# Stacked query and key rows ordered dimension-major in a decoder layer

## The chip, the cores and the metric

The kernel runs on one core of one Trainium2 chip, as a single launch. The metric is device time in microseconds (us): three runs of the kernel before took 504.91, 505.18 and 507.63, with a median of 505.18.

## What is computed

One decoder layer for a batch of 8 sequences of 256 tokens with 256 features, in three residual blocks, each on a layer norm without weights. The first is a retention block without softmax, the second attends from the tokens to a context with 16 heads of 16 dimensions, the third is a mixture of 16 experts of which each token takes one.

```python
x = x + retention(layernorm(x), wq1, wk1, wv1, theta)
x = x + cross_attention(layernorm(x), ctx, ctx)      # 16 heads of 16
x = x + experts(layernorm(x), gate_w, w1, w2)        # 16 experts, 160 slots each
# cross_attention, per head h:
q = query @ wq + bq;  k = key @ wk + bk;  v = value @ wv + bv
scores = einsum('bqhd,bkhd->bhqk', q, k) - causal    # a sum over d, 16 numbers
attn = softmax(scores / 16);  out = (attn @ v) @ wo + bo
```

A score is a sum over the 16 dimensions of a head. In which order the terms of that sum stand is free, as long as queries and keys have the same order.

## The kernel before, in words

The 8 sequences are worked on in 4 pairs of 512 tokens. Tokens or features lie on the 128 partitions.

Queries and keys reach the score product as a stack of 16-bit pieces. The projection of 8 heads (a half g of the 16) comes out with 128 rows, ordered by dimension and then head: row d*8+h. Each float32 value is split into three bfloat16 parts (high, middle, low), which stand in `parts[:, which, g, part, :]`: 128 partitions by 512 tokens, 1 KB in a partition. Six products of parts (`COMBOS`) are kept for a score. So a head's stack has 6 * 16 = 96 rows (`KS`): for each of the six combinations c the 16 dimensions d. The stacks are `qst` (in `region_q`) and `kst` (in `region_k`), with 96 partitions, and in a partition, for each of two pairs in turn, 16 heads by 512 tokens. Two more rows, 96 and 97, hold the negated row maxima and ones; these let the second score product come out shifted.

The step from `parts` to the stacks moves data between partitions and is made by DMA: for each pair, for queries and keys, for each g, one copy for each combination (L305 to L308). That is 24 copies a pair and 96 in all. Each reads 128 partitions by 1 KB and writes 16 partitions by 8 KB (8 heads by 1 KB), 128 KB in all. SyncE issues them, one after the other, on one queue; the six of a g wait for the semaphore `split_ok`, which VectorE raises when it has written the low part (L721). Each copy adds 16 to `stack_in[p]`.

TensorE works through a fixed order written out in the code: steps T, twelve to a sequence. In a step it makes a score product (`scores`, L1030 to L1044: a mask product, then two or four products over the stack's 96 rows), the second, shifted score product of an earlier step (`shifted`, L1072 and L1076), a piece of the projection of the next pair (`project`, L1007 to L1018) and pieces of the output projection and the routing (`visit`). At the first score product of a pair it waits for all 24 stacking copies of the pair (L1028). VectorE takes row maxima of each score product (L747, L751); GpSimd and ScalarE do the masks, exponentials and splits. The projection of pair 0 is made in the middle of the retention block (L1161 to L1165), that of pairs 1 to 3 in the steps of the pair before. SyncE's queue also carries, around the stacking copies, the maxima rows (`max_rows`, L313), the next pair's context `cx` (L299) and finished rows (L320). After the last step come the experts.

Of the kernel before, what the change touches and what calls it, by code (L numbers as in the profile page):

```python
# [33 lines left out]
H, DH = 16, 16  # L34
HG = P // DH
# [6 lines left out]
COMBOS = ((0, 0), (0, 1), (1, 0), (1, 1), (0, 2), (2, 0))  # L42
KS = len(COMBOS) * DH
# [17 lines left out]
def decoder_layer(nc, x, ctx_in, wq1, wk1, wv1, theta, wq, bq, wk, bk, wv, bv, wo, bo,  # L61
# [6 lines left out]
    with ExitStack() as stack:  # L68
# [57 lines left out]
        qst = cut([2, H, PT], BF16, KM)  # L126
# [14 lines left out]
        kst = cut([2, H, PT], BF16, KM)  # L141
# [114 lines left out]
        def _(sp):  # L256
# [39 lines left out]
            def project(p, i):  # L296
                if i == 4 and p + 1 < PAIRS:
                    sp.wait_ge(pj_pe, 10 * p + 4)
                    sp.dma_start(cx[:], ctx_v[:, TPP * (p + 1):TPP * (p + 2), :]).then_inc(c_in[p + 1], 16)  # L299
                if 5 <= i <= 8:  # L300
                    which, g = (i - 5) // 2, (i - 5) % 2
                    sp.wait_ge(split_ok, (2 * p + which) * G + g + 1)
                    if i == 5 and p >= 2:
                        sp.wait_ge(st_pe, 3 * NU * 2 * (p - 1))
                    for c, combo in enumerate(COMBOS):  # L305
                        dst = (qst, kst)[which][c * DH:(c + 1) * DH, p % 2, g * HG:(g + 1) * HG, :]
                        sp.dma_start(dst, parts[:, which, g, combo[which], :]  # L307
                                     ).then_inc(stack_in[p], 16)  # L308

# [13 lines left out]
            for i in range(10):  # L323
                project(0, i)
            sp.wait_ge(o1_pe, NT)
            load_w(0)
            for T in STEPS:
                for b, v in visits_at(T, SP_VISITS):
                    visit(b, v)
                if turned_at(T) is not None:  # L330
                    max_rows(turned_at(T))
                if piece_at(T):
                    project(*piece_at(T))
# [1019 lines left out]
```

## Time and profile before

| What | Value |
|---|---|
| median of three runs | 505.18 us |
| span of the profiled execution, first to last instruction | 502.1 us |
| mean granted TensorE clock (1 is full) | 0.932 |
| TensorE products busy | 427.3 us (85% of the span) |
| VectorE / ScalarE / GpSimd busy | 237.2 / 149.6 / 160.1 us |
| DMA queue of SyncE, share of 16 engines' span | 49.8% |
| chain that ended last: stacking copies of keys (DMA), their issue (SPq L307) | 8%, 4% |

The page has no separate total for the profiled execution; the span is the part between its first and last instruction, and the three runs lie 2.8 to 5.5 us above it. A granted clock of 1.00 is 2.4 GHz and one of 0.50 is 1.2 GHz; a value between is a mean over a stretch with both. A line of the timeline with a bracket tells how long the engine had been idle before it, and on what it waited.

### The profile page before, as it was taken

What the parts mean: (1) busy time and instruction counts of PE and PEld (TensorE: products, weight loads), DVE (VectorE), ACT (ScalarE), POOL (GpSimd) and SP (SyncE); (2) the same over time, 40 slices, a digit from 0 to 9 for tenths busy, and PEclk for the clock granted to TensorE, in tenths of its full rate; (3) what the DMA queues carried; (4) which work ended last, traced back from release to release, by engine and by line L of the source; (5) the groups of instructions that cost most, each with busy time, mean ns of one, the idle gap of its engine ahead of it and who ended that gap; (6) DMA issues with size and microseconds to landing.
All of it is one profiled execution on the core that took longest, in us unless ns stands there. A gap on an engine that the chain in (4) does not pass through costs nothing.

```text
span 502.1 us, 8799 instructions
## 1 busy us (share of the span) xinstructions
PE 427.3 (85%) x3482; PEld 356.0 (71%) x3482; DVE 237.2 (47%) x627; ACT 149.6 (30%) x309; POOL 160.1 (32%) x236
## 2 busy tenths in 40 slices
PE   4999983979299787998289878889999999999992
PEld 4798572636176565657256656889999999999991
DVE  5679562677166964698367744321211311221220
ACT  1211520125075524654145544001212212121110
POOL 4536631045034732455134453210121121112112
PEclk9799997789789887999699999979999999999997
DMA  8910299439801991039701001359776876777100
GB/s 262 324 38 1 60 125 110 144 99 129 95 1 44 130 153 35 22 52 148 120 1 45 24 27 36 117 179 374 233 256 217 280 251 205 251 264 250 38 10 13
DMA packets 53112, 64.83 MB, mean 129 GB/s; under 512 B 5212, under 2 KB 47981, under 8 KB 53072
## 3 DMA queue, kind: packets, MB, share of 16 engines
q1 hardware_dynamic: 50080, 60.09, 49.8%
q0 software_dynamic: 2304, 3.85, 2.7%
q8 instruction: 28, 0.46, 0.4%
q10 hardware_dynamic: 688, 0.33, 0.3%
q14 instruction: 12, 0.10, 0.1%
HBM read 42.87 MB, written 9.51 MB: 104 GB/s over the span
## 4 chain that ended last, share of the span: by engine, by line
PE 51%; DVE 17%; DMA 15%; issue 5%; SPq 4%; POOL 4%; ACT 3%; DVEq 0%; POOLq 0%; ACTq 0%
PE bank L1231 10%; PE bank L1207 10%; DMA region_k<-parts 8%; SPq L307 4%; PE bank L1011 4%; DMA region_q<-slots 3%; DMA out_dram<-region_q 3%; PE bank L1097 3%; PE bank L1122 2%; PE bank L1110 2%; PE bank L1076 2%; PE bank L1042 2%; DVE mx L751 2%; PE bank L894 1%; PE bank L1017 1%
## 5 line engine op out<-in xcount | busy, mean ns | idle before, releaser
L439 POOL TENSOR_SCALAR_AFFINE_SELECT pT<-pT 128x256 f32<-128x256 f32 (+1 forms) x96 | 48.0, 512 | 80.8 <-ACT pT L558 80.1
L485 POOL DMA_INDIRECT out_dram<-region_q x32 | 29.1, 910 | 134.6 <-DVE region_q L871 129.7
L558 ACT ACTIVATE pT<-bank 128x512 f32<-128x512 f32 x96 | 55.7, 598 | 49.4 <-PE bank L1072 30.8
L862 DVE TENSOR_SCALAR region_q<-region_q 80x256 f32<-80x256 f32 x32 | 11.7, 406 | 104.1 <-DMA region_q<-slots 102.6
L504 ACT ACTIVATE region_q<-bank 128x320 f32<-128x320 f32 (+1 forms) x40 | 18.8, 469 | 103.1 <-PE bank L1231 63.6
L751 DVE TENSOR_REDUCE mx<-bank 128x2 f32<-128x512 f32 x64 | 42.8, 682 | 4.0 <-PE bank L1042 4.0
L747 DVE TENSOR_REDUCE mx<-bank 128x4 f32<-128x512 f32 x32 | 21.8, 683 | 40.6 <-PE bank L1033 40.5
L1030 PE MATMUL bank<-mask_b,ident_b 128*128 128x512 bf16 x32 | 13.4, 419 | 31.7 <-DMA region_k<-parts 31.7
L1231 PE MATMUL bank<-region_q,region_k 128*128 128x160 f32 x256 | 36.4, 301 | 0.0
L1207 PE MATMUL bank<-region_q,region_k 128*128 128x160 f32 x256 | 36.1, 299 | 0.0
L1207 PEld LDWEIGHTS bank<-region_q,region_k 128*128 128x128 f32 x256 | 35.2, 190 | 0.0
L1231 PEld LDWEIGHTS bank<-region_q,region_k 128*128 128x128 f32 x256 | 35.0, 191 | 0.0
L605 ACT ACTIVATE region_q<-bank 128x480 f32<-128x480 f32 (+1 forms) x32 | 16.1, 504 | 54.2 <-PE bank L1207 54.2
L894 PE MATMUL bank<-ones_b 128*128 128x128 bf16 x400 | 30.5, 237 | 1.4 <-POOL seen L368 1.4
L1030 PEld LDWEIGHTS bank<-mask_b,ident_b 128*128 128x128 bf16 x32 | 3.2, 99 | 37.2 <-issue 36.7
L894 PEld LDWEIGHTS bank<-ones_b 128*128 128x128 bf16 x400 | 27.4, 108 | 2.9 <-POOL seen L368 1.4
L1097 PE MATMUL bank<-pT,region_v 128*32 128x128 f32 (+1 forms) x512 | 28.1, 338 | 0.0
L504 ACT ACTIVATE oT<-bank 128x256 f32<-128x256 f32 (+1 forms) x40 | 17.0, 424 | 33.3 <-PE bank L1097 28.4
L1042 PE MATMUL bank<-region_k,region_q 96*128 96x256 bf16 x128 | 26.8, 294 | 0.0
L1076 PE MATMUL bank<-region_q,region_k 98*128 98x256 bf16 x128 | 26.5, 290 | 0.0
L430 POOL TENSOR_TENSOR qk<-qk,parts 128x512 f32<-128x512 f32 x16 | 20.0, 1248 | 8.7 <-ACT parts L550 8.7
L1097 PEld LDWEIGHTS bank<-pT,region_v 128*32 128x32 f32 x512 | 13.6, 111 | 12.7 <-issue 5.3
(156 smaller groups left out, 887.8 us busy)
## 6 DMA issues: line engine op xcount, KB each, us to landing
region_k<-in_L_ffn_w_dram SPq DMA_DIRECT2D x16, 1024.0 KB, 7.7
region_w<-in_L_ffn_w_dram SPq DMA_DIRECT2D x8, 1024.0 KB, 7.6
region_v<-in_L_ffn_w_dram SPq DMA_DIRECT2D x8, 1024.0 KB, 6.4
region_q<-parts SPq DMA_DIRECT2D x48, 128.0 KB, 5.2
region_k<-parts SPq DMA_DIRECT2D x48, 128.0 KB, 9.0
slots<-blank SPq DMA_DIRECT2D x1, 2600.0 KB, 14.5
region_q<-slots SPq DMA_DIRECT2D x16, 162.5 KB, 2.5
xs<-in_x_dram SPq DMA_DIRECT2D x4, 512.0 KB, 5.0
```

Source lines behind the costliest of these rows:

```text
L439: pool.affine_select(out=view, in_=view, compare_op=ALU.is_ge, fill=0.0, base=0, pattern=[[0, heads], [1, P]], channel_multiplier=-1).then ...
L485: pool.indirect_dma_start(out=out_rows, out_offset=bass.IndirectOffsetOnAxis(ap=xd[:, e % 3, j, D + 3:REC].bitcast(U32), axis=0), in_=yo[: ...
L504: return act.activation(dst, src, ACT.Copy)
L558: act.activation(pT[:, n % 6, :], bank[2 + n % 2], ACT.Exp, scale=1.0 / D ** 0.5).then_inc(exp_ok, 1)
L747: dve.tensor_reduce(mx[:, b % 2, 0, U * u:U * u + U], SCORE_BANK[n % 3].rearrange("p (h k) -> p h k", h=U), AX, ALU.max).then_inc(s_max, 1)
L751: dve.tensor_reduce(mx[:, b % 2, 1, h:h + 2], SCORE_BANK[n % 3].rearrange("p (h k) -> p h k", h=2), AX, ALU.max).then_inc(s_max, 1)
L894: pe.matmul(bank[7][:, 0:P], ones_b[:], ones_b[:], start=True, stop=True)
L1042: last = pe.matmul(dst[:, i * S:(i + 1) * S], qst[0:KS, p % 2, h, o + P:o + S], kst[0:KS, p % 2, h, o:o + S], start=False, stop=(i == 1), ...
L1076: last = pe.matmul(dst[:, i * S:(i + 1) * S], kst[:, p % 2, h, o:o + P], qst[:, p % 2, h, o:o + S], start=True, stop=True)
L1097: last = pe.matmul(dst, lhs, rhs, start=(kt_ == 0), stop=(kt_ == 1), skip_group_check=True)
L1207: last = pe.matmul(bank[1 + f // 3][:, (f % 3) * CAP:(f % 3 + 1) * CAP], w1_s[e % WR][:, k, f * P:(f + 1) * P], xdT[:, k, :], start=(k == ...
L1231: last = pe.matmul(bank[4][:, k * CAP:(k + 1) * CAP], w2_s[e % WR][:, f, k * P:(k + 1) * P], hT[:, f, :], start=(f == 0), stop=(f == FT - ...
```

## The change

Row d*6+c of the stack now holds dimension d of combination c; before, it was row c*16+d. Both stacks, of queries and of keys, change alike. A stacking copy therefore writes partitions c, c+6, c+12 and so on up to c+90, where it wrote the 16 neighbours c*16 to c*16+15. Its source, its size, its place in the queue and its semaphore stay, and so does every other instruction of every engine: the list of instructions on each engine is the same in both kernels, and the score products still run over rows 0 to 95.

```diff
                     for c, combo in enumerate(COMBOS):
-                        dst = (qst, kst)[which][c * DH:(c + 1) * DH, p % 2, g * HG:(g + 1) * HG, :]
+                        dst = (qst, kst)[which][c:KS:len(COMBOS), p % 2, g * HG:(g + 1) * HG, :]
                         sp.dma_start(dst, parts[:, which, g, combo[which], :]
                                      ).then_inc(stack_in[p], 16)
```

## Rows read from the trace of the kernel before

**Rows 1.** The page's first line.

```profile
span 502.1 us, 8799 instructions
```

**Rows 2.** Longest wait of TensorE, 50 to 260 us: total us, times, longest.

```profile
PE bank L1030 <- DMA region_k<-parts: 31.7, 4, 9.4
```

**Rows 3.** Timeline of TensorE, first score product of each pair: start, us, [idle before].

```profile
88.13 0.59 PE L1030 MATMUL bank<-mask_b,ident_b 128*128 128x512 bf16 x1 [8.71 <-DMA region_k<-parts]
...
136.61 0.58 PE L1030 MATMUL bank<-mask_b,ident_b 128*128 128x512 bf16 x1 [9.35 <-DMA region_k<-parts]
...
191.21 0.58 PE L1030 MATMUL bank<-mask_b,ident_b 128*128 128x512 bf16 x1 [4.70 <-DMA region_k<-parts]
...
247.95 0.59 PE L1030 MATMUL bank<-mask_b,ident_b 128*128 128x512 bf16 x1 [8.92 <-DMA region_k<-parts]
```

**Rows 4.** Timeline of SyncE's issues: pair 0, then the last of each pair.

```profile
60.35 7.78 SPq L307 DMA_DIRECT2D region_q<-parts  x12
68.17 8.99 SPq L307 DMA_DIRECT2D region_k<-parts  x12
...
76.53 0.63 SPq L307 DMA_DIRECT2D region_k<-parts  x1
...
125.22 1.26 SPq L307 DMA_DIRECT2D region_k<-parts  x2
...
184.63 1.54 SPq L307 DMA_DIRECT2D region_k<-parts  x1
...
236.49 2.26 SPq L307 DMA_DIRECT2D region_k<-parts  x2
```

**Rows 5.** L307: all key copies, pair 0's first and last copy; then L320.

```profile
L307 SPq DMA_DIRECT2D region_k<-parts x48: 546/606/1828, 68.2 to 238.2; - x48
...
L307 SPq DMA_DIRECT2D region_q<-parts x1: 632/632/632, 60.3 to 60.3; - x1
DMA to landing us min/median/max: 3.3/3.3/3.3
...
L307 SPq DMA_DIRECT2D region_k<-parts x1: 626/626/626, 76.5 to 76.5; - x1
DMA to landing us min/median/max: 11.5/11.5/11.5
...
L320 SPq DMA_DIRECT2D out_dram<-rec x8: 372/378/595, 167.9 to 321.6; - x8
DMA to landing us min/median/max: 2.1/3.0/7.7
```

**Rows 6.** Windows: stretch, us, PE PEld DVE ACT POOL busy, PEclk, DMA share, GB/s.

```profile
55.60:57.60 2.00, 2.00 (x6) 0.79 (x5) 0.00 (x0) 1.07 (x2) 0.77 (x2) 1.00 0.75 252
...
79.42:88.13 8.71, 0.00 (x0) 0.03 (x1) 0.62 (x2) 0.00 (x0) 0.00 (x0) 0.69 0.92 99
...
127.26:136.61 9.35, 0.00 (x0) 0.03 (x1) 0.11 (x1) 0.38 (x1) 0.00 (x0) 0.68 0.92 104
136.61:139.98 3.37, 3.37 (x19) 2.50 (x20) 1.57 (x3) 1.19 (x2) 0.80 (x2) 0.50 0.00 0
141.70:143.71 2.01, 2.01 (x26) 1.79 (x23) 1.29 (x2) 1.51 (x4) 0.47 (x1) 1.00 0.00 0
186.50:191.21 4.71, 0.01 (x2) 0.04 (x2) 1.71 (x6) 0.38 (x1) 0.95 (x2) 0.72 0.94 142
...
239.03:247.95 8.92, 0.00 (x1) 0.03 (x1) 1.71 (x6) 0.38 (x1) 0.95 (x2) 0.73 1.04 156
...
68.32:70.80 2.48, 2.45 (x11) 2.20 (x12) 1.87 (x4) 0.00 (x0) 1.88 (x2) 1.00 1.16 125
89.58:93.87 4.29, 4.29 (x13) 3.34 (x13) 1.68 (x4) 0.00 (x0) 0.00 (x0) 0.60 0.00 0
169.11:171.21 2.10, 0.00 (x1) 0.03 (x2) 2.03 (x10) 0.77 (x5) 0.98 (x1) 1.00 1.16 122
171.21:178.31 7.10, 6.57 (x28) 4.88 (x28) 4.57 (x15) 2.96 (x6) 4.21 (x6) 0.52 1.14 159
```

## The prediction

> **What bounds the kernel now.** I read the chain of waits on the page first: TensorE products fill half of it, but the stacking copies of the keys stand in it with 8% and their issue with 4%, some 60 us of a span of 502.1 [rows 1]. Then the waits by engine: TensorE waited four times for these copies, 31.7 us in all, by far its longest wait in that stretch [rows 2]. Then the timeline at the four places, which are the first score product of each pair: 8.71, 9.35, 4.70 and 8.92 us idle, 31.7 together [rows 3]. Last the windows over those four waits. Nothing else works in them: TensorE 0, VectorE at most 1.71 us, ScalarE 0.38, GpSimd 0.95, while the DMA engines are busy for 0.92 to 1.04 of the time [rows 6]. So the copies are late, and they are late because the DMA engines are full and not because the copies are issued late.
>
> How full is told by pair 0. SyncE issues the twelve query copies in 7.78 us, one each 0.65 us, and the last key copy at 76.53 [rows 4]. The first copy lands 3.3 us after its issue, at 63.65, the last 11.5 us after its issue, at 88.0 [rows 5]. That is 23 copies in 24.4 us, 1.06 us each: the DMA engines take 1.06 us for what SyncE issues each 0.65 us, and the difference piles up to some 8 us.
>
> And they are full at a low rate. In two of the waits, with little but stacking copies running, they moved 99 and 104 GB/s at a share of 0.92. A copy's packet is 1 KB (one partition of `parts`), so a packet held an engine for 16 * 0.92 * 1.024 / 99 = 0.15 us. The load of `cx` also has rows of 1 KB and ran at 252 GB/s with a share of 0.75, which is 16 * 0.75 * 1.024 / 252 = 0.049 us a packet [rows 6]. Both have 128 partitions at one end. What the copy has and the load has not is an end of 16 neighbouring partitions, and a source in the core's own memory.
>
> **The change part by part.** Nothing is removed, added or moved: 96 copies of 128 KB, with the same issue order, waits and semaphores. The score products read the same 96 partitions with the sum over rows in another order, which costs nothing. Only the write end of a copy changes, from 16 neighbours to 16 partitions spread over 91.
>
> First term, the copy's time in the DMA engines, now 1.06 us. No copy of this kernel writes in such a spread, so I bound it: at worst it stays 1.06; at best it is that of the `cx` load at a full share, 128 KB at 252 / 0.75 = 336 GB/s, 0.39 us. I take the side of the load, because a packet at 0.049 us is what transfers with a wide end show and the narrow end is the one thing that changes. The exact value matters little: below the 0.65 us of the issues no backlog can form.
>
> The Trainium skill, "SBUF — State Buffer", section "Door 1: The DMA port swizzle", has the mechanism: a partition's number decides which of 16 ports a DMA goes through, partitions 0 to 15 share four of them, and a transfer to them was measured at 104 GB/s against 328 for all 128 partitions. The trace agrees on the first figure, with 99 and 104 GB/s in the waits [rows 6]. By its formula the 16 spread partitions meet 13 ports with at most two on one; no run shows that yet. By that a copy would take an estimated 0.4 to 0.6 us, and the sum below would not change.
>
> Second term, landing without a backlog. The copy at the head of the queue landed in 3.3 us, its own slow drain included; the quickest 256 KB row write of L320 landed in 2.1 [rows 5]. I take the middle, 2.7, and keep 2.1 and 3.3 as ends. TensorE then starts some 0.1 us later, as it did at 88.13 after a landing at 88.0.
>
> Third term, the four waits, each from when TensorE came free (start less idle) [rows 3] and the last issue [rows 4]:
> Pair 0: free at 79.42; last issue 76.53, landing 79.2. The wait is about 0.1 instead of 8.71: 8.6 gained (8.2 to 8.7).
> Pair 1: free at 127.26; last issue 125.22 + 1.26 - 0.61 = 125.87, start at 128.7. Wait 1.4 instead of 9.35: 7.9 gained (7.3 to 8.5).
> Pair 2: free at 186.51; the last issue at 184.63 took 1.54, some 0.9 longer than its like, so I count from 185.5; start at 188.4. Wait 1.9 instead of 4.70: 2.8 gained (2.2 to 3.4).
> Pair 3: free at 239.03; last issue 236.49 + 2.26 - 0.61 = 238.1, start at 240.9. Wait 1.9 instead of 8.92: 7.0 gained (6.4 to 7.6).
> Together 26.3 us, from 24.1 to 28.2. The other engines idled in these waits too, so no work was being caught up there that would now be missed; everything behind the score product moves forward with it. What is late next is the issue itself: the last split releases six issues of 0.65 us and a landing, and for pairs 1 to 3 this ends 1.4 to 1.9 us after TensorE is free.
>
> Fourth term, the clock. The granted clock fell to a mean of 0.68 to 0.73 in the waits and stood at 0.50 when TensorE resumed; three steps of score products took 3.37 us there, and 2.01 at 1.00 with four transposes more (141.70) [rows 6]. In pair 0 the retention products at 89.58 took 4.29 us, and the same ones of the pair before took 2.48 at a clock of 1.00 (68.32). With pair 0's wait gone, its 1.8 us come back. In pairs 1 to 3 at least 1.4 us each is at stake, but a wait of 1.4 to 1.9 us is left; and after a wait of 2.10 us at 169.11 the clock stood at 0.52 for 7.10 us [rows 6]. So I count half of 4.2, 2.1. Together 3.9 us; the ends are 0, where the short waits and new ones cost as much clock as the long ones, and 8, where all four stretches run at 1.00 and the transposes behind them too.
>
> Sum: 26.3 + 3.9 = 30.2 us off a span of 502.1, 471.9. The median of the runs lies 3.1 above the span, which the change does not touch: 505.2 - 30.2 = 475.0 us.
>
> **The rivals.**
> Partial relief: the read end limits too. Each copy reads 128 partitions in 1 KB pieces, and which engine takes which of them is not in the profile. At 0.8 us a copy a backlog of 0.15 us a copy stays. The last landing of pair 0 would come at 63.65 + 23 * 0.8 - 0.25 = 81.8, a wait of 2.5 instead of 8.71; the others, with 12 to 24 copies queued, gain some 5.5, 1.5 and 4.5. With 2 for the clock that is 20 us off: 485. For it speaks that no row shows a copy inside the core with a wide end; against it that L320, which reads 128 partitions, can land 256 KB in 2.1 us [rows 5]. Chance 0.09.
> No change: a copy from this memory to itself is slow whatever its partitions, since each byte is read and written there. Then 1.06 us stays and the time is 505. For it speaks that all 96 copies alike took this time; against it that nothing in the rate but the narrow end sets them apart from the two fast kinds, and that their rate is a third of those. Chance 0.06.
> The Trainium skill, same page, "The DMA setup-cost knee", speaks for this rival in another way: a transfer costs about 2 us fixed plus its bytes at 436 GB/s, so that 128 KB would be an estimated 2.3 us of which only 0.3 could depend on ports. The trace contradicts it as a reason for these waits: copies landed at a spacing of 1.06 us behind one another, and the last one 8.2 us later after its issue than the first [rows 5].
> Slower: the issue. If a destination that steps by six partitions made SyncE's issue longer than the 0.546 to 0.606 us of now [rows 5], and longer than 1.06 us a copy, the issue would take the backlog's place. At 1.3 us, pair 0's 24 copies would end 24 * 0.24 = 6 us later than now and the last twelve of each other pair 3 us later: 15 us in all, 520. For it speaks that SyncE's L307 is on the chain with 4% already and has no slack; against it that copies, rows and bytes are as many as before. It decides from 1.06 us on. Chance 0.05.
>
> **How the numbers follow.** The forecast has 0.80. Its own range is 475.0 with the ends of the terms: 28.2 + 8 off gives 469, 24.1 + 0 gives 481; with some 4 us for what shifts in the steps, 465 to 485. With the partial case it reaches to 490 and holds a little over 0.8. Faster by over 0.5% (2.5 us, about what a measurement of this kernel can tell from no change) has the forecast and the partial case: 0.89. Within 0.5%: 0.07, the case of no change and 0.01 of the slower one, since an issue a little over 1.06 us would still be within. Slower: 0.04.
>
> **What would show it.** In the changed kernel's profile the wait of L1030 for the copies should fall from 31.7 to some 5 us, pair 0's to under 1. Copies should land 2.1 to 3.3 us after their issue throughout, the last of a pair as soon as the first. Issues should stay at 0.65 us each. Packets should come near 0.05 us, so that the DMA share while copies run falls well under 0.9. The clock's low stretch after pair 0's wait should be gone. The prediction is wrong if the copies still land at a spacing of 1.06 us, if the issues grow, or if the landings are early and the time is given back in the steps behind, as new waits of TensorE for row maxima or exponentials.

## The result and the profile after

The changed kernel takes 466.05 us, the median of four runs; the kernel before, in the same set, 505.88. The ratio is 0.924 with a 95% interval of 0.918 to 0.931: some 38 us off by the ratio, 39.8 by the medians, where 30 were forecast and the range was 465 to 490. Two later sets gave the unedited changed kernel 0.930 (0.924 to 0.936) and 0.929 (0.924 to 0.933), 35 to 36 us off. The median of the first set lies at the favourable end, 1 us inside the range. Some executions of either kernel took over 1.5% longer than the fastest of their set; the ratios leave them out, the medians do not.

| | before | after |
|---|---|---|
| span of the profiled execution | 502.1 us | 463.8 us |
| TensorE's waits for the stacks, 50 us to the last score product | 31.7 us, 4 times | 4.3 us, 3 times |
| a copy, from issue to landing, median | 5.2 (queries), 9.0 (keys) us | 2.4 us |
| mean granted TensorE clock | 0.932 | 0.971 |
| SyncE's DMA queue, share of 16 engines' span | 49.8% | 41.5% |

The longest wait of TensorE in the changed kernel, 50 to 230 us (total us, times, longest), answers to [rows 2]:

```profile
PE bank L1033 <- DMA region_k<-parts: 4.3, 3, 1.8
```

The first score products of the four pairs in its timeline (start, us, idle before in brackets), which answer to [rows 3]. The mask product of L1030 is missing from this trace at these places, so the four products behind it (L1033) carry the wait:

```profile
76.62 0.39 PE L1033 MATMUL bank<-region_k,region_q 96*128 96x128 bf16 x4
...
115.02 0.39 PE L1033 MATMUL bank<-region_k,region_q 96*128 96x128 bf16 x4 [1.36 <-DMA region_k<-parts]
...
161.84 0.39 PE L1033 MATMUL bank<-region_k,region_q 96*128 96x128 bf16 x4 [1.78 <-DMA region_k<-parts]
...
208.62 0.39 PE L1033 MATMUL bank<-region_k,region_q 96*128 96x128 bf16 x4 [1.18 <-DMA region_k<-parts]
```

Pair 0 waits no more; the others wait 1.36, 1.78 and 1.18 us where they waited 9.35, 4.70 and 8.92. The products take 0.39 us at all four places; at the level of 0.50 they took 0.63 before.

The copies of the changed kernel, all 96, with shortest, median and longest issue in ns and the landing in us; and the issues of pair 0. They answer to [rows 4, 5]:

```profile
L307 SPq DMA_DIRECT2D region_q<-parts x48: 546/603/2197, 57.5 to 196.6; - x48
L307 SPq DMA_DIRECT2D region_k<-parts x48: 545/602/1791, 65.3 to 205.9; - x48
...
DMA to landing us min/median/max: 2.3/2.4/4.2
```

```profile
57.48 7.73 SPq L307 DMA_DIRECT2D region_q<-parts  x12
65.26 8.91 SPq L307 DMA_DIRECT2D region_k<-parts  x12
```

The issues are as they were, 0.64 us each in the first twelve, with one long one among the keys. But a copy lands after 2.4 us in the median and 4.2 at most, the last of pair 0 as soon as its first. The backlog is gone. From 60 to 65 us the DMA engines are busy for 0.76 of the time at 202 GB/s; that is 16 * 0.76 * 1.024 / 202 = 0.062 us a packet, where 0.15 was read before and 0.05 was looked for.

Where the 38.3 us between the two profiles lie is seen by stretches, cut where the maxima of a sequence are turned (L1054). The windows of the kernel before (stretch, us, busy PE PEld DVE ACT POOL, clock, DMA share, GB/s); they hold, in turn, the wait of pair 0, of pair 1, none, of pair 2, of pair 3:

```profile
60.35:104.86 44.51, 30.91 (x168) 23.61 (x167) 22.39 (x54) 8.79 (x14) 9.29 (x9) 0.88 0.77 118
...
126.09:154.93 28.84, 19.49 (x182) 14.15 (x183) 10.17 (x18) 12.25 (x23) 5.95 (x13) 0.82 0.35 39
154.93:185.33 30.40, 27.63 (x208) 18.67 (x208) 24.52 (x59) 13.29 (x28) 17.82 (x24) 0.89 0.80 122
185.33:211.74 26.41, 21.07 (x201) 15.49 (x199) 14.82 (x43) 13.27 (x28) 8.76 (x16) 0.87 0.25 43
...
237.86:267.00 29.14, 18.56 (x181) 12.86 (x180) 15.09 (x43) 9.83 (x22) 8.73 (x16) 0.82 0.39 66
```

The same stretches of the changed kernel:

```profile
57.48:91.00 33.52, 28.51 (x167) 22.03 (x168) 22.27 (x54) 8.79 (x14) 9.30 (x10) 1.00 0.54 157
...
112.48:131.12 18.64, 16.96 (x179) 12.83 (x183) 9.99 (x18) 12.06 (x23) 5.91 (x13) 1.00 0.08 22
131.12:158.89 27.77, 24.14 (x206) 16.73 (x208) 24.59 (x59) 13.29 (x28) 17.78 (x24) 1.00 0.50 139
158.89:180.15 21.26, 18.52 (x198) 14.15 (x199) 14.92 (x43) 13.07 (x28) 8.71 (x16) 1.00 0.15 46
...
206.27:224.92 18.65, 15.70 (x179) 11.57 (x179) 15.02 (x43) 9.74 (x22) 8.61 (x16) 1.00 0.16 48
```

The stretches with a wait are shorter by 10.99, 10.20, 5.15 and 10.49 us, 36.8 together. The waits account for 27.4 of it (31.7 less 4.3). The other 9.4 us go with the clock: the four stretches ran at 0.82 to 0.88 and now run at 1.00. The stretch without a wait for the stacks (154.93) is 2.6 us shorter too, at 1.00 where it had 0.89. How much of these two amounts belongs to this one execution is seen in e6. What is left, 38.3 - 36.8 - 2.6 = -1.1, is made of parts in which no copy's landing is waited for: 2.9 us less before the first copy (57.48 against 60.35), 2.4 more in the experts, and smaller ones.

### The profile page after: what moved, and what is told of

Read it like the earlier page. It is cut to its first block, busy times and chain, and to the rows that moved or that the text cites. A ratio compares the mean times of both kernels' runs of the same rounds, so it can differ in the third digit from the quotient of the medians.

```text
span 463.8 us, 8780 instructions
## 1 busy us (share of the span) xinstructions
PE 415.2 (90%) x3463; PEld 351.1 (76%) x3482; DVE 235.5 (51%) x627; ACT 149.1 (32%) x309; POOL 159.9 (34%) x236
## 3 DMA queue, kind: packets, MB, share of 16 engines
q1 hardware_dynamic: 50080, 60.09, 41.5%
## 4 chain that ended last, share of the span: by engine, by line
PE 63%; DVE 17%; DMA 6%; issue 5%; POOL 3%; ACT 3%; SPq 2%; DVEq 0%; POOLq 0%; ACTq 0%
PE bank L1207 14%; PE bank L1231 13%; PE bank L1011 4%; PE bank L1097 3%; PE bank L1122 3%; PE bank L1017 2%; PE bank L933 2%; DVE mx L751 2%; PE bank L943 2%; PE bank L894 2%; PE bank L1110 2%; DMA region_q<-slots 2%; PE bank L1076 2%; DVE x3n L789 2%; PE bank L1042 2%
## 5 line engine op out<-in xcount | busy, mean ns | idle before, releaser
L1076 PE MATMUL bank<-region_q,region_k 98*128 98x256 bf16 x128 | 24.8, 274 | 0.0
L1042 PE MATMUL bank<-region_k,region_q 96*128 96x256 bf16 x128 | 24.7, 275 | 0.0
L454 POOL DMA_INDIRECT slots<-rec,slot_u x16 | 16.5, 1031 | 17.6 <-DVE slot_u L821 13.5
L1207 PE MATMUL bank<-region_q,region_w 128*128 128x160 f32 x128 | 21.1, 331 | 0.5 <-ACT region_q L504 0.5
```

The source lines that it names most:

```text
L1042: last = pe.matmul(dst[:, i * S:(i + 1) * S], qst[0:KS, p % 2, h, o + P:o + S], kst[0:KS, p % 2, h, o:o + S], start=False, stop=(i == 1), ...
L1076: last = pe.matmul(dst[:, i * S:(i + 1) * S], kst[:, p % 2, h, o:o + P], qst[:, p % 2, h, o:o + S], start=True, stop=True)
L1207: last = pe.matmul(bank[1 + f // 3][:, (f % 3) * CAP:(f % 3 + 1) * CAP], w1_s[e % WR][:, k, f * P:(f + 1) * P], xdT[:, k, :], start=(k == ...
```

## The experiments

The theory: a copy is as slow as its write end, and of that the number of its engines that meet in one place; the rest of the gain is the clock that no longer falls in the waits. Rivals: a source inside the core is slow by itself; the read end sets 0.59 us; the gain beyond the waits came from elsewhere.

### e1 and e2: only the keys spread

The query copies keep 16 neighbours and leave their backlog, so that the first key copies show their bare time, not hidden by the issue.

```diff
-dst = (qst, kst)[which][c * DH:(c + 1) * DH, p % 2, g * HG:(g + 1) * HG, :]
+rows = (slice(c * DH, (c + 1) * DH), slice(c, KS, len(COMBOS)))[which]              # e1
+rows = (slice(c * DH, (c + 1) * DH),
+        slice(32 * (c // 2) + c % 2, 32 * (c // 2 + 1), 2))[which]                  # e2
+dst = (qst, kst)[which][rows, p % 2, g * HG:(g + 1) * HG, :]
```

> Only the key copies write every sixth partition; the query copies write 16 neighbours as before. Query and key rows no longer match, so the scores are meaningless here; only the times of the copies are read. The query copies are drained at about 1.06 us each and leave a backlog, so the first key copies of a pair are not held up by their issue (0.65 us each) and their landings show the bare time of a spread copy. Theory (the narrow destination was the limit): key copies land 0.40 to 0.60 us after one another while the backlog lasts, the last key copy of pair 0 lands 2.4 to 3.5 us after its issue, and the four waits of L1030 fall from 31.7 to under 10 us in all. Rival (the destination's width is only part of it, copies inside the core are slow by themselves, and the changed kernel merely fell below the issue's 0.65 us): landings 0.62 to 0.75 us apart, waits over 10 us.

> As e1, but the key copies write every second partition: copy c writes partitions 32*(c//2) + c%2 + 2*d, 16 partitions within 32. Scores are meaningless here too. Theory A (what counts is how many different groups of partitions a copy's 16 engines meet at once, and a stretch of 32 partitions meets half as many as one of 91): key copies in the backlog land 0.52 to 0.68 us apart, more than in e1, less than the 1.06 of neighbours. Theory B (any gap between neighbours is enough): the same spacing as e1. Theory C (the spread must reach both halves of the partitions): 0.9 to 1.06, hardly better than neighbours. The Trainium skill, SBUF - State Buffer, Door 1, has 32 neighbouring partitions on 8 of 16 ports and measured 189 GB/s there; by that a copy of 128 KB would take an estimated 0.69 us, which is theory A.

Seven key copies of pair 0 in e1, in the view of their line (issue times in us, landing after the issue), and its wait for the stacks:

```profile
L308 SPq DMA_DIRECT2D region_k<-parts x7: 597/610/612, 68.5 to 72.4; - x7
...
DMA to landing us min/median/max: 7.6/7.8/7.9
```

```profile
PE bank L1031 <- DMA region_k<-parts: 12.9, 4, 4.3
```

And in e2:

```profile
L308 SPq DMA_DIRECT2D region_k<-parts x7: 597/607/614, 69.0 to 72.9; - x7
...
DMA to landing us min/median/max: 8.2/8.3/8.3
```

```profile
PE bank L1031 <- DMA region_k<-parts: 17.5, 4, 6.9
```

In e1 the landings follow one another by (72.4 - 68.5 - 0.3) / 6 = 0.60 us: the backlog shrinks while the issues go on. In e2 it is (72.9 - 69.0 - 0 to 0.1) / 6 = 0.63 to 0.65, where the expectation of e5 takes over 0.66: the backlog just about stands. Neighbours take 1.06. So a gap of two does nearly all, against the idea that both halves of the partitions must be reached. The result of e1 is mixed for the theory: the spacing is at the slow end of what it expected, while the waits of 12.9 us, and a last copy of pair 0 that still landed some 6 us after its issue, are over its bounds. At 0.60 us against an issue of 0.65 a backlog takes far longer to clear than I had reckoned. What limits a spread copy at 0.59 to 0.60 us was left open, and e5 was made for that.

### e3: the kernel before, kept warm in its waits

```diff
 if n % (6 * NU) == 0:
+    if p == 0:
+        pe.wait_ge(pr_ok, 4 * PAIRS)
+    else:
+        pe.wait_ge(m_ok, 2 * p)
+    stay_warm((140, 150, 70, 140)[p])
     pe.wait_ge(stack_in[p], STACKED)
```

> The kernel before, with its slow copies, and with 140, 150, 70 and 140 idle products (128 columns, 0.056 us each at full clock) put ahead of the four waits for the stacks. They fill the waits without shortening them. Theory (of the 38 us between the two profiles some 27 are the waits and 9 to 12 the clock that fell in them): the waits on the copies plus the products stay at about 31 us in all, the granted clock stays at 1.00 through the four places, and the time falls by 8 to 12 us, to 494 to 498. Rival (the clock costs nothing in the end, since other engines set the pace of the steps, and the gain beyond the waits came from elsewhere): 503 to 507.

The time fell from 503.94 to 496.19 us, a ratio of 0.983 (0.977 to 0.990), with the copies as slow as before (landing up to 13.3 us). Windows at its four waits (columns as above):

```profile
79.50:88.00 8.50, 7.69 (x136) 7.53 (x135) 0.62 (x2) 0.00 (x0) 0.00 (x0) 1.00 1.05 111
127.00:136.00 9.00, 6.91 (x119) 6.61 (x117) 0.24 (x1) 0.02 (x1) 0.00 (x0) 1.00 0.86 97
186.00:191.00 5.00, 4.88 (x68) 3.75 (x66) 2.73 (x6) 2.19 (x4) 1.53 (x4) 1.00 0.24 56
240.00:248.00 8.00, 7.22 (x94) 5.73 (x91) 4.35 (x8) 3.40 (x7) 1.72 (x4) 1.00 0.24 45
```

TensorE is busy with idle products, which stand behind two more waits for results of VectorE, and the clock is at 1.00. Together the four places are as long as before: from the first idle product to the first score product 8.2, 10.6, 4.2 and 8.6 us pass, 31.6 together. From there to the next turn of the maxima it is 14.4, 16.3, 18.5 and 18.1 us, where the kernel before took 16.7, 18.3, 20.5 and 19.1: the same work is 7.3 us shorter in this profile. The ratio gives 1.7% of 503.9 us, 8.5 us (5 to 12). That is the clock's price of the four waits by itself, and the 9.4 us of the stretches lie within it. The rival, that the clock costs nothing in the end, falls.

### e4: both stacks on every second partition

```diff
-dst = (qst, kst)[which][c * DH:(c + 1) * DH, p % 2, g * HG:(g + 1) * HG, :]
+rows = slice(32 * (c // 2) + c % 2, 32 * (c // 2 + 1), 2)
+dst = (qst, kst)[which][rows, p % 2, g * HG:(g + 1) * HG, :]
```

> Queries and keys both written to every second partition (32*(c//2) + c%2 + 2*d); the result is as before. Theory A (half the spread, about 0.6 us a copy, which is still under the issue's 0.65): the time is that of the changed kernel within 3 us, 464 to 470, landings 2.4 to 3.2 us after the issue. Theory C (needs both halves of the partitions): a backlog returns and the time is 490 or more.

468.89 us, a ratio of 0.930 (0.925 to 0.936), as the changed kernel in its later sets. Its copies land like this, the longest later than the 3.2 us expected:

```profile
DMA to landing us min/median/max: 2.4/2.5/3.9
```

The order by sixths is not the only one that does: a copy of some 0.64 us (e2) is still hidden behind an issue of 0.65.

### e5: copies by themselves

Behind the last output of the changed kernel, eight bursts of six copies of 256 KB to 16 partitions each:

```diff
+SETS = ([slice(16 * c, 16 * c + 16) for c in range(6)],                              # neighbours
+        [slice(32 * (c // 2) + c % 2, 32 * (c // 2 + 1), 2) for c in range(6)],      # every second
+        [slice(48 * (c // 3) + c % 3, 48 * (c // 3 + 1), 3) for c in range(6)],      # every third
+        [slice(c, 96, 6) for c in range(6)])                                         # every sixth
+for rows in SETS:  # then once more with wq_s[:] (128 partitions by 2 KB) as the source
+    for r in rows:
+        sp.dma_start(xs[r, :, :], x_v[r, :, :]).then_inc(bench, 16)
+    n += 96
+    sp.wait_ge(bench, n)
```

> The changed kernel with eight bursts of six copies behind its last output, nothing else running; the time of the whole is of no interest. Every copy writes 16 partitions by 16 KB (256 KB), issued each some 0.65 us. Bursts 1 to 4 read rows of 1 KB of x from device memory, bursts 5 to 8 read 128 partitions by 2 KB inside the core; each set writes first 16 neighbours, then every second, every third and every sixth partition. e1 and e2 gave 0.59 us a copy of 128 KB (222 GB/s) for every sixth, about 0.66 (199 GB/s) for every second, and neighbours 1.06 (124 GB/s). Theory (only the write end counts, by the group of partitions that most of the 16 engines meet): from device memory and from inside the core alike some 105 to 130 GB/s to neighbours, 190 to 220 to every second, 220 or more to every sixth. For every third, the Trainium skill's port map (SBUF - State Buffer, Door 1) puts up to three of a copy's partitions on one port, where every second and every sixth have at most two; by that an estimated 150 to 200 GB/s. Rival 1 (a source inside the core is slow): from device memory 250 GB/s or more to neighbours too. Rival 2 (0.59 us is the read end's limit, not the write end's): every sixth from device memory well above 222 GB/s, above 280, while from inside the core it stays at 222.

Windows inside the eight bursts, in that order (the last two columns are DMA share and GB/s):

```profile
465.00:474.00 9.00, 0.00 (x0) 0.00 (x0) 0.00 (x0) 0.00 (x0) 0.00 (x0) 0.50 1.16 130
479.00:485.00 6.00, 0.00 (x0) 0.00 (x0) 0.00 (x0) 0.00 (x0) 0.00 (x0) 0.50 1.11 207
489.50:496.50 7.00, 0.00 (x0) 0.00 (x0) 0.00 (x0) 0.00 (x0) 0.00 (x0) 0.50 1.13 168
500.00:506.00 6.00, 0.00 (x0) 0.00 (x0) 0.00 (x0) 0.00 (x0) 0.00 (x0) 0.50 1.07 228
510.50:521.00 10.50, 0.00 (x0) 0.00 (x0) 0.00 (x0) 0.00 (x0) 0.00 (x0) 0.50 1.07 116
525.50:531.00 5.50, 0.00 (x0) 0.00 (x0) 0.00 (x0) 0.00 (x0) 0.00 (x0) 0.50 1.07 202
535.50:542.00 6.50, 0.00 (x0) 0.00 (x0) 0.00 (x0) 0.00 (x0) 0.00 (x0) 0.50 1.07 169
546.00:551.50 5.50, 0.00 (x0) 0.00 (x0) 0.00 (x0) 0.00 (x0) 0.00 (x0) 0.50 1.05 216
```

From device memory: 130 GB/s to neighbours, 207 to every second partition, 168 to every third, 228 to every sixth. From inside the core: 116, 202, 169, 216. The source hardly matters and the write end decides, so both rivals fall: neighbours are slow from device memory too, and every sixth from device memory stays at 228 instead of passing 280. Every third is slower than every second though it spreads wider, so distance is not the rule.

The burst of every third partition is not even: its first three copies write within partitions 0 to 47, its last three within 48 to 95. Windows in its first and second half, from device memory and from inside the core:

```profile
489.50:492.50 3.00, 0.00 (x0) 0.00 (x0) 0.00 (x0) 0.00 (x0) 0.00 (x0) 0.50 1.14 132
494.60:497.00 2.40, 0.00 (x0) 0.00 (x0) 0.00 (x0) 0.00 (x0) 0.00 (x0) 0.50 0.99 195
534.50:538.50 4.00, 0.00 (x0) 0.00 (x0) 0.00 (x0) 0.00 (x0) 0.00 (x0) 0.50 1.10 145
540.40:542.50 2.10, 0.00 (x0) 0.00 (x0) 0.00 (x0) 0.00 (x0) 0.00 (x0) 0.50 0.99 213
```

The same step gives 132 to 145 GB/s in one half of the partitions and 195 to 213 in the other, so the step is not the rule either.

The Trainium skill, "SBUF — State Buffer", section "Door 1: The DMA port swizzle", maps partitions to 16 ports; by its formula at most four, two, three and two of a copy's 16 partitions share a port in the four sets, and the measured order agrees. In the third set it is three in the first three copies and two in the last three, and the two halves of that burst agree as well. The page's asymptote counts the ports that a range reaches, at 27.2 GB/s each; that would be an estimated 354 GB/s or more for the 13 ports of every sixth (14 in its last two copies; the prediction has 13 for all) and 218 for the 8 of every second. The trace has 216 to 228 and 202 to 207, so here the count of ports does not give the rate. The order of all rates follows the fullest port: four partitions on it 116 to 130 GB/s, three 132 to 145, two 195 to 228. The profile does not show ports, so this stays an inference from the map and the rates.

### e6 and e8: the changed kernel again

> The changed kernel once more, unedited, for a second profile. Two parts of the difference between the first two profiles lie where no stacking copy runs: 2.9 us before the first copy, and 2.4 us the other way in the experts. If these belong to single executions and not to the change, this profile has its first copy nearer to 60 us and an expert part nearer to 163 us, with the time within 0.8% of 466, and the four waits for the stacks again at 4 to 5 us. If they belong to the change they come back.

> The changed kernel, unedited, beside e9 on the same chip, for the size of the difference that e6 and e7 left open (468.9 and 464.6 us without their slowest runs, intervals that overlap). Theory (issue was left on the path) and rival alike: 465 to 470 us.

e6: 469.65 us, ratio 0.930; e8: 466.99 us, ratio 0.929. In e6's profile the first copy is issued at 60.52 and the experts take 163.4 us, as in the kernel before; so the 2.9 us at the start and the 2.4 in the experts belong to single executions. The waits for the stacks came to 5.6 us, a little over what was expected, because one last key copy landed 4.1 us after its issue. Waits of TensorE, then its timeline and a window behind that wait, in e6:

```profile
PE bank L1033 <- DMA region_k<-parts: 5.6, 3, 3.6
```

```profile
118.64 0.63 PE L1033 MATMUL bank<-region_k,region_q 96*128 96x128 bf16 x4 [3.64 <-DMA region_k<-parts]
```

```profile
118.64:120.60 1.96, 1.96 (x14) 1.65 (x14) 0.91 (x2) 0.60 (x1) 0.20 (x1) 0.50 0.00 0
```

A wait of 3.64 us was followed by 0.50 again, where those of 1.18 to 1.78 in the first profile were not. The four stretches with a wait, in e6:

```profile
60.52:94.04 33.52, 28.51 (x167) 22.02 (x168) 22.28 (x54) 8.79 (x14) 9.29 (x10) 1.00 0.54 157
113.83:137.54 23.71, 19.76 (x180) 14.47 (x184) 10.17 (x18) 12.25 (x23) 5.95 (x13) 0.86 0.08 21
166.85:187.34 20.49, 18.55 (x198) 14.10 (x199) 14.78 (x43) 13.07 (x28) 8.63 (x16) 1.00 0.13 41
213.46:233.56 20.10, 17.24 (x178) 12.38 (x179) 15.00 (x43) 9.81 (x22) 8.70 (x16) 0.92 0.14 42
```

They are 31.1 us shorter than in the kernel before, of which the waits are 26.1 (31.7 less 5.6). That leaves 5.0 us beyond the waits, where the first profile had 9.4.

The length of a wait alone does not tell what the clock does behind it. In e5, the changed kernel up to its last output, the wait of pair 1 (L1052 is L1033 there) was 1.83 us and the clock stood at 0.50 behind it:

```profile
116.19 0.63 PE L1052 MATMUL bank<-region_k,region_q 96*128 96x128 bf16 x4 [1.83 <-DMA region_k<-parts]
```

```profile
116.19:119.40 3.21, 3.21 (x20) 2.61 (x20) 1.79 (x3) 1.19 (x2) 1.02 (x2) 0.50 0.03 8
```

And the wait of 2.10 us for ScalarE (L1146, at 169.11 in [rows 6]) stands in all eleven profiles of this study. In ten of them the clock of the 7 us behind it was 0.51 to 0.76; in the first profile of the changed kernel alone it was 1.00. First that one, then e6:

```profile
147.41:154.41 7.00, 5.93 (x60) 4.81 (x62) 6.38 (x21) 3.67 (x8) 4.68 (x6) 1.00 0.57 154
153.82:160.82 7.00, 6.09 (x39) 4.74 (x43) 4.87 (x17) 2.96 (x6) 4.15 (x5) 0.76 0.56 151
```

So the 2.6 us of the stretch at 154.93 belong mostly to that one execution and not to the change.

### e7 and e9: the high parts issued early

Three of the six copies of a half read only the high part, which ScalarE writes before the split.

```diff
-sp.wait_ge(split_ok, (2 * p + which) * G + g + 1)
 if i == 5 and p >= 2:
     sp.wait_ge(st_pe, 3 * NU * 2 * (p - 1))
-for c, combo in enumerate(COMBOS):
+sp.wait_ge(pj_act, 8 * p + 4 + 2 * which + g + 1)
+highs = [x for x in enumerate(COMBOS) if x[1][which] == 0]
+others = [x for x in enumerate(COMBOS) if x[1][which] != 0]
+for c, combo in highs + others:
+    if (c, combo) == others[0]:
+        sp.wait_ge(split_ok, (2 * p + which) * G + g + 1)
```

> The changed kernel, and of the six copies of a half the three that read only the high part are issued as soon as ScalarE has written it, ahead of the wait for the split; the other three follow the split. Issue is what is left on the path (0.65 us a copy, six behind the last split). Theory: three issues, 1.95 us, leave the path at each of pairs 1 to 3; the waits for the stacks fall from 4.3 us to under 1 and the time by some 3 to 4 us, to 462 to 463. Rival (the clock and the waits beside it shift so that nothing is left): within 1 us of the changed kernel in the same call.

> The kernel of e7, unedited, beside e8. Theory (three issues of 0.65 us leave the path at each of pairs 1 to 3): 3 to 5 us under e8, with no wait of L1030 or L1033 for the stacks above 0.5 us. Rival (the difference in e7 was one of executions): within 1.5 us of e8.

e7: 464.85 us, ratio 0.921 (0.917 to 0.925), beside e6 with 0.930. e9: 464.76 us, ratio 0.922 (0.918 to 0.926), beside e8 with 466.99 us and 0.929 (0.924 to 0.933). Twice 0.7 to 0.9% less, which is 3.5 to 4.4 us by the ratios and 2.2 us by the medians of e8 and e9. The intervals overlap, but run by run the six of e9 (462.16 to 465.71 us) and the seven of e8 (465.62 to 476.64) overlap by 0.1 us alone. So there is a gain, and its size is not settled; e9 by its medians stays short of the 3 to 5 us expected. The mechanism is plain in e9's waits of TensorE:

```profile
PE bank L1037 <- issue: 2.1, 13, 0.2
...
PE bank L1076 <- DMA region_q<-mrow: 1.3, 1, 1.3
```

TensorE's list of waits has no entry for the stacks any more (L1037 is L1033 here); one new wait of 1.3 us, for a row of maxima, has come up behind. By its ratios of 0.921 and 0.922 it is the fastest version of this study.

## Why the prediction came out as it did

The bound. That TensorE waited for full DMA engines, and that they were full because a copy's write end was narrow, is shown: e5 finds the rate of neighbours from either source (116 to 130 GB/s) and e1 and e2 the change of rate by the write end alone.

First term, the copy's time. Bounded by 0.39 and 1.06 us, with anything under 0.65 taken as enough; measured 0.60 in e1 and 0.59 in e5 (128 KB at 222 GB/s, the mean of its two bursts). The value that I leaned to, that of the `cx` load at 0.39, was wrong: a spread over 91 partitions does not bring the rate of 128. It did not matter, since 0.60 is still under the 0.65 of the issues, but only by 8%. That margin is luck, as no row of the kernel before could tell 0.60 from 0.70.

Second and third term, landing and waits. Landing 2.4 us where 2.7 was taken; waits of 0, 1.36, 1.78 and 1.18 us where 0.1, 1.4, 1.9 and 1.9 were forecast. The gain of the waits is 27.4 us against 26.3. The start of pair 2 is 0.1 us too late in the sum (185.5 + 2.7 + 0.1 is 188.3), which changes nothing. What is late next is the issue behind the last split, as said, and e7 and e9 show it by taking half of it off.

Fourth term, the clock: this is the term that was mis-sized, 3.9 us for what measured 9.4 at the four places in the first profile, 5.0 in e6's, and 8.5 (5 to 12) by itself in e3. Two choices made it small. I priced each of the later places at the 1.4 us of three steps, though the low stretch went on behind them; and I counted only half, because waits of 1.4 to 1.9 us were left and a wait of 2.10 us stood ahead of a low stretch in the kernel before. In that kernel the clock stood at 0.50 to the end of these windows:

```profile
82.80:93.00 10.20, 4.87 (x17) 3.73 (x18) 1.95 (x4) 0.00 (x0) 0.00 (x0) 0.50 0.40 43
130.60:140.80 10.20, 4.19 (x23) 3.18 (x23) 2.08 (x3) 1.77 (x3) 1.04 (x2) 0.50 0.46 51
188.60:195.40 6.80, 4.19 (x23) 3.18 (x23) 3.04 (x6) 1.78 (x3) 1.86 (x3) 0.50 0.30 57
243.20:253.40 10.20, 5.45 (x38) 3.19 (x39) 3.03 (x6) 1.79 (x3) 1.54 (x3) 0.50 0.46 67
```

Counted from where TensorE resumed (88.13, 136.61, 191.21, 247.95) that is 18.7 us of work at half the clock, and half of it, some 9.4, was at stake where I took 1.8 + 4.2. In the first profile the clock stayed at 1.00 behind all three short waits, so all of it came back; behind the 3.64 us in e6 and the 1.83 in e5 it did not, which is the doubt that I had halved the term for. The 2.10 us wait (L1146) is still there in the changed kernel. I had read the low stretch behind it as the price of its own wait and gave it no part in the sum; ten of eleven profiles bear that out, and the 2.6 us of the first profile are the exception.

Of the 8.1 us by which the first span (463.8) is under the forecast one (471.9), 1.1 are the waits, 5.5 the clock at the four places and 2.6 that exception, less 1.1 in the parts without a copy's landing. The mechanism held and the size came out low, and that the first set ended so near the lower end of the range has a part of luck in it: by the two later ratios some 35.5 us came off, and the waits of e6 (26.1) and the price of e3 (8.5) make up 34.6 of them.

The rivals. Partial relief by the read end: e5 finds copies from inside the core within 5% of those from device memory where the write end is spread, so the read end is not what limits them, and 0.60 us is not the 0.8 that this case was built on. No change: out. Slower by the issue: the issue of a stepped destination takes 0.602 us, as before. The Trainium skill, "SBUF — State Buffer", section "The DMA setup-cost knee", by which 128 KB take an estimated 2.3 us, mostly fixed, agrees with the landings of 2.4 us that are left without a queue; as a reason for no change it is contradicted, since with the same bytes the last landing came down from 11.5 us.

## What to carry to other kernels

When DMA engines are busy at a third of the rate of other transfers, look at the partitions of the narrow end before the size or the number of transfers; if the order of rows is free, choose one in which a transfer does not write neighbours, and measure it, since the widest spread was not what counted. Compare the time of one transfer with the time of its issue: beneath the issue nothing more was gained here (e4 with some 0.64 us a copy and e6 with 0.60 both gave 0.930), and the next thing is to issue less behind the last wait. Price a long wait of TensorE at its length and, on top, the work behind it at the lower clock: here 31.7 us of waits carried 8.5 us more (5 to 12).

## What the runs showed of the hardware that was not expected

A destination of every third partition is slower (168 and 169 GB/s) than one of every second (207 and 202), though it is spread wider; and every sixth, over all of 91 partitions, is hardly faster than every second (228 and 216). Within the burst of every third, the copies to partitions 0 to 47 ran at 132 to 145 GB/s and those to 48 to 95 at 195 to 213. Neither the spread of a destination nor its step is thus a measure of its rate. Waits of 1.18 to 1.78 us left the granted clock at 1.00 in the first profile of the changed kernel, one of 1.83 us in e5 and one of 3.64 us in e6 were followed by 0.50, and behind one and the same wait of 2.10 us the clock fell in ten profiles of eleven. What a short wait costs is thus not told by one profile.
